# Two decoder layers on one core: one common order of work for both batches instead of one order per map stage

## The diff under test

The lists of pairs that numbered the norms and turns are gone: the semaphores for variance, deviation, normalised and turned tokens exist per batch. A generator `plan()` gives one order of steps, and all engines walk through it. Stages (0, 0) and (0, 1) have the same company as before, but batch 0's `after0` beside (0, 1) ends at step 28. From there its remaining steps run one at a time, with two steps of batch 1's `after0` beside each, up to step 40 of batch 1. Then stage (1, 0) runs beside batch 1's preparation, whose tiles are now six steps apart, and stage (1, 1) beside `after1` of batch 0 as before. So that both batches can be under way, batch 1 takes PSUM banks 0 and 1 up to `PREP` and other buffers for its mixture (the two rows of `KP0` for `RA` and `RB`, its own parts of `exl`, `shl`, `oh`). The padded turns go through two banks, keys in one and queries in the other, instead of four. The zeroing of `QP0` ahead of the preparation moves from DVE to POOL, to the first step of stage (0, 1).

```diff
 LAST_STEP = STEPS - QSTEPS + TAKE_AT
-NORMS = [(0, 0), (0, 1)] + [(k, b) for b in (0, 1) for k in (1, 2, 3, 4)] + \
-        [(k, b) for b in (0, 1) for k in (5, 6)] + [(7, 0), (7, 1)]
-TURNS = [(0, 0), (0, 1)] + [(k, b) for b in (0, 1) for k in (1, 2)] + [(3, 0), (3, 1)]
 TURN_LATER, MAX_STEPS = 5, STEPS + 1
 OUT0, LN1, ADD1, NORM2, TURN1, INNER, EXPS, GATED, UP = 0, 6, 6, 11, 13, 17, 19, 22, 27
 LN3, ADD3, NORM4, TURN2, PREP = 28, 30, 33, 39, 41
-AFTER0 = PREP + TB + 2
+APART = (1, 6)
+NORM_AT, PARTS_AT, LOW_AT, TURN_AT = (1, 1), (1, 2), (2, 3), (2, 5)
+AFTER0 = tuple(PREP + (TB - 1) * APART[b] + TURN_AT[b] + 1 for b in range(B))
 OUT1, LN5, ADD5, NORM6, TURN3, ROUTE, ROUTED_EXP = 0, 3, 8, 14, 15, 16, 19
 AFTER1 = ROUTED_EXP + 1
+def plan():
+    def beside(l, b, stage, b2, first, last):
+        for step in range(max(LAST_STEP + 1, last - first)):
+            if step <= LAST_STEP:
+                yield "attend", l, b, step
+            if first + step < last:
+                yield stage, 0, b2, first + step
+    yield from beside(0, 0, "maxima", 1, 0, MAX_STEPS)
+    yield from beside(0, 1, "after0", 0, 0, MEET)
+    for step in range(max(AFTER0[0] - MEET, -(-PREP // PACE))):
+        if MEET + step < AFTER0[0]:
+            yield "after0", 0, 0, MEET + step
+        for late in range(PACE * step, min(PACE * (step + 1), PREP)):
+            yield "after0", 0, 1, late
+    yield from beside(1, 0, "after0", 1, PREP, AFTER0[1])
+    yield from beside(1, 1, "after1", 0, 0, AFTER1)
+    for step in range(AFTER1):
+        yield "after1", 0, 1, step
+MEET, PACE = LAST_STEP + 1, 2
 SHARED_AT = {OUT1 + TB: (0, 1), ROUTE + 1: (2,)}
 SILU_AT = {NORM6: (0, 1), ROUTED_EXP: (2,)}
...
+            i, rest = divmod(step - PREP - at, APART[b])
+            return i if not rest and 0 <= i < TB else None
+        def after0_bank(b, step):
+            return 0 if b and step < PREP else 6
+        def project_banks(b, i):
+            return (6, 7) if b or i % 2 == 0 else (4, 5)
+        def padded_banks(b):
+            return (6, 7) if b else (2, 3)
         def map_of(l, n):
...
-            attend(0, 1, lambda step: after0(0, step), AFTER0)
-            attend(1, 0, lambda step: after0(1, step), AFTER0)
-            attend(1, 1, None, 0)
+            def attend(l, b, step):
+                if (l, b, step) == (0, 1, 0):
+                    pool.wait_ge(s_rqps, 2 * TB)
+                    pool.memset(QP0[:, :, :, :], 0.0).then_inc(s_zero, 1)
+                if step < STEPS:
+                    keep_past(l, b, step)
+            for stage, l, b, step in plan():
+                if stage == "attend":
+                    attend(l, b, step)
+                elif stage == "after0":
+                    after0(b, step)
...
-                for step in range(max(LAST_STEP + 1, steps)):
-                    if step < STEPS:
-                        scores(l, b, step)
-                    if weighs_at(step):
-                        weigh(l, b, *weighs_at(step))
-                    if step < steps:
-                        beside(step)
+            def attend(l, b, step):
+                if step == 0 and l == 0 and b == 1:
+                    pe.wait_ge(s_rq, 2 * TB)
+                if step == 0 and l == 1:
+                    pe.wait_ge(s_tev, 2 * NT + 2 * TB * (b + 1))
+                    pe.wait_ge(s_tevk, 2 * TB * (b + 1))
+                    pe.wait_ge(s_ve, TB * (b + 1))
+                if step == 0 and l == 1 and b == 0:
+                    pe.wait_ge(s_xt[1], 3)
+                if step < STEPS:
+                    scores(l, b, step)
+                if weighs_at(step):
+                    weigh(l, b, *weighs_at(step))
             def max_beside(step):
...
@@ -661,88 +710,107 @@
             def after0(b, step):
+                lo, hi_ = after0_bank(b, step), after0_bank(b, step) + 1
                 for r in range(TB // 2):
                     tiles, at, n = (2 * r, 2 * r + 1), OUT0 + 3 * r, b * TB // 2 + r
                     if step == at:
                         if r == 0:
                             pe.wait_ge(s_pve, 4 * (b + 1))
+                            if b:
+                                pe.wait_ge(s_p, 2 * STEPS)
...
                 if step == TURN2:
-                    turn_tokens(2, b, 6)
-                i = step - PREP
-                if 0 <= i < TB:
+                    turn_tokens(2, b, lo)
+                i = prep_tile(b, step, 0)
+                if i is not None:
                     c = b * TB + i
                     if i == 0:
                         pe.wait_ge(s_w1, 16)
-                        pe.wait_ge(s_xt, turn_no(2, b))
-                    if i == 1:
-                        pe.wait_ge(s_pve, 4 * (b + 2))
-                    if i >= 2:
+                        pe.wait_ge(s_xt[b], 3)
+                    if b == 0 and i == 1:
+                        pe.wait_ge(s_pve, 8)
+                    if b == 0 and i >= 2:
                         pe.wait_ge(s_qkve1, c - 1)
                         pe.wait_ge(s_ve, c - 1)
-                    project(b, i, bank(6 - 2 * (i % 2)), bank(7 - 2 * (i % 2)))
-                i = step - PREP - 2
-                if 0 <= i < TB:
+                    if b:
+                        pe.wait_ge(s_qkve1, c)
+                        pe.wait_ge(s_ve, c)
+                    if b and i:
+                        pe.wait_ge(s_tevk, 2 * c)
+                        pe.wait_ge(s_tev, 2 * NT + 2 * c)
+                    qk, v = project_banks(b, i)
+                    project(b, i, bank(qk), bank(v))
+                i = prep_tile(b, step, TURN_AT[b])
+                if i is not None:
                     c = b * TB + i
                     pe.wait_ge(s_pad, NT + c + 1)
                     pe.wait_ge(s_hi2, c + 1)
-                    for n, (q, g0) in enumerate(tunits(1)):
-                        if i == 0:
-                            pe.wait_ge(s_p, (b + 2) * STEPS)
-                        elif q:
-                            pe.wait_ge(s_tev, 2 * NT + 2 * (c - 1) + n - 1)
-                        else:
-                            pe.wait_ge(s_tevk, 2 * (c - 1) + n + 1)
+                    if b:
+                        pe.wait_ge(s_qkve1, c + 1)
+                        pe.wait_ge(s_ve, c + 1)
+                    elif i == 0:
+                        pe.wait_ge(s_p, 2 * STEPS)
+                    for half in range(2):
+                        if c or half:
+                            pe.wait_ge(s_tevk, 2 * c + half)
                         for g in range(4):
-                            mm = pe.transpose(bank(n)[:, g * P:(g + 1) * P],
-                                              QKP1[:, c % 2, q, (g0 + g) * P:(g0 + g + 1) * P], ident[:, :])
+                            mm = pe.transpose(bank(padded_banks(b)[0])[:, g * P:(g + 1) * P],
+                                              QKP1[:, c % 2, 0, (4 * half + g) * P:(4 * half + g + 1) * P], ident[:, :])
+                        mm.then_inc(s_tps, 1)
+                        if c or half:
...
@@ -826,20 +895,15 @@
             pe.wait_ge(s_ld, 64)
             pe.wait_ge(s_rq, TB)
             pe.wait_ge(s_mrd, len(MUNITS))
-            attend(0, 0, max_beside, MAX_STEPS)
-            pe.wait_ge(s_rq, 2 * TB)
-            attend(0, 1, lambda step: after0(0, step), AFTER0)
-            pe.wait_ge(s_tev, 2 * NT + 2 * TB)
-            pe.wait_ge(s_tevk, 2 * TB)
-            pe.wait_ge(s_ve, TB)
-            attend(1, 0, lambda step: after0(1, step), AFTER0)
-            pe.wait_ge(s_tev, 2 * NT + 2 * NT)
-            pe.wait_ge(s_tevk, 2 * NT)
-            pe.wait_ge(s_ve, NT)
-            attend(1, 1, lambda step: after1(0, step), AFTER1)
-            for step in range(AFTER1):
-                after1(1, step)
+            for stage, l, b, step in plan():
+                if stage == "attend":
+                    attend(l, b, step)
+                elif stage == "maxima":
+                    max_beside(step)
+                elif stage == "after0":
+                    after0(b, step)
+                else:
+                    after1(b, step)
             pe.wait_ge(s_oh, B)
             for c in range(NT):
...
+                    if c == 0:
+                        sc.wait_ge(s_zero, 1)
+                    if c >= 2:
+                        sc.wait_ge(s_tps, 2 * NT + 4 * (c - 1))
+                    high_parts1(sc, did, *parts1(c))
+                i = prep_tile(b, step, NORM_AT[b])
+                if i is not None:
                     c = b * TB + i
-                    for n in (2, 3):
-                        store_padded(b, i, 2 * NT + 4 * c + n, *tunits(1)[n], bank(n))
+                    sc.wait_ge(s_ss, c + 1)
+                    root(ss[:, c % 2, :], rs1[:, c % 2, :], eps_sb[:, 1:2], s_rs1)
+                i = prep_tile(b, step, 0)
+                if i is not None:
+                    c = b * TB + i
+                    sc.wait_ge(s_qkv, NT + c + 1)
```

(107 more changed lines are left out.)

158 lines of the change are left out of this document (60 added, 98 removed).

## What the kernel has to compute

```python
x = x + _layernorm(_L0_attn_ref(_layernorm(x), ...))   # RMS norm, q/k/v with biases, rope, 16 heads of 16
x = x + _layernorm(_L0_ffn_ref(_layernorm(x), ...))    # 8 experts of 16, top 2, all computed and gated
x = x + _layernorm(_L1_attn_ref(_layernorm(x), ...))   # 8 heads, two maps each, y1 - lam * y2
x = x + _layernorm(_L1_ffn_ref(_layernorm(x), ...))    # 64 experts of 64, top 4, and 2 shared experts
# layer 1's attention
q1 = _rotary(_rms_norm(q[..., 0, :])); q2 = _rotary(_rms_norm(q[..., 1, :]))   # same for k1, k2
y = _causal_attn(q1, k1, v, scale) - lam * _causal_attn(q2, k2, v, scale)
```

## Where the time went without the edit

| | us |
|---|---|
| time, median of 3 (lowest, highest) | 669.81 (667.31, 670.12) |
| the profiled execution's own time | 668.47 |
| its span in the trace | 666.5 |
| busy: PE, PE weight load, DVE, ACT, POOL | 489.6, 310.2, 339.2, 226.2, 181.0 |

### Profiler output for the unedited kernel

How to read it: one execution, slowest core, us unless ns; L and a number is a source line. 1 busy time by engine, 2 the same in 40 slices (tenths; PEclk the granted TensorE clock), 3 DMA queues, 4 the chain that set the end, 5 groups by cost and what they waited for, 6 DMA issues and landing times.

```text
span 666.5 us, 8777 instructions
## 1 busy us (share of the span) xinstructions
PE 489.6 (73%) x2581; PEld 310.2 (47%) x2581; DVE 339.2 (51%) x1149; ACT 226.2 (34%) x461; POOL 181.0 (27%) x276
## 2 busy tenths in 40 slices
PE   2777778887886377788385958775768999998630
PEld 1444434433443245335154524442346888886330
DVE  5354685454344672513535145159604666663635
ACT  2231124332464163545134654242022334430311
POOL 5110002111232021321003221011074555513752
PEclk9887665555977598986778876778567999999875
DMA  6000010000000000000000200597034555534332
GB/s 195 16 1 1 0 48 0 1 0 1 0 1 1 0 1 0 17 1 0 1 0 1 96 0 1 184 386 250 0 83 118 163 165 161 161 117 128 108 97 78
DMA packets 29846, 43.08 MB, mean 65 GB/s; under 512 B 3568, under 2 KB 20976, under 8 KB 29808
## 3 DMA queue, kind: packets, MB, share of 16 engines
q1 hardware_dynamic: 25200, 30.00, 13.3%
q0 software_dynamic: 4608, 12.59, 7.4%
HBM read 32.09 MB, written 10.49 MB: 64 GB/s over the span
## 4 chain that ended last, share of the span: by engine, by line
PE 54%; DVE 16%; issue 10%; ACT 8%; POOL 6%; DMA 3%; another core or an unknown queue 2%; POOLq 0%; SPq 0%; DVEq 0%; ACTq 0%
PE PSUM L620 10%; PE PSUM L913 9%; PE PSUM L593 6%; PE PSUM L567 5%; PE PSUM L903 4%; PE PSUM L744 3%; POOL QP L549 3%; PE PSUM L634 3%; DVE st L1189 2%; PE PSUM L894 2%; DVE H L1199 2%; PE PSUM L560 2%; PE PSUM L780 2%; PE PSUM L570 1%
## 5 line engine op out<-in xcount | busy, mean ns | idle before, releaser
L1004 ACT ACTIVATE PR<-PSUM 128x1024 f32<-128x1024 f32 (+1 forms) x96 | 82.0, 880 | 83.7 <-PE PSUM L634 83.5
L502 POOL TENSOR_SCALAR_AFFINE_SELECT PR<-PR 128x256 f32<-128x256 f32 x128 | 52.8, 428 | 184.3 <-ACT PR L1004 183.7
L1270 DVE CUSTOM_DVE_ANT_0 XN<-PSUM,XN 128x128 f32<-128x128 f32 (+3 forms) x128 | 56.7, 488 | 38.1 <-PE PSUM L593 37.7
L539 POOL DMA_INDIRECT QP<-tokens,tok_of x64 | 60.8, 950 | 41.3 <-PE PSUM L894 35.3
L913 PE MATMUL PSUM<-arena,QP 128*128 x256 | 70.1, 399 | 2.2 <-ACT QP L1152 2.2
L620 PE MATMUL PSUM<-PR,VA 128*32 128x256 f32 (+3 forms) x512 | 60.7, 571 | 12.2 <-DVE XT L1319 9.8
L593 PE MATMUL PSUM<-KTr,QT 32*128 32x128 f32 (+3 forms) x128 | 53.7, 585 | 13.2 <-DVE mx L1270 9.3
L634 PE MATMUL PSUM<-QT,KTr 32*128 32x384 f32 (+7 forms) x256 | 53.1, 452 | 12.8 <-ACT PR L1004 10.3
L913 PEld LDWEIGHTS PSUM<-arena,QP 128*128 128x128 f32 x256 | 50.9, 201 | 9.9 <-issue 2.8
L371 POOL TENSOR_TENSOR QP<-QK,QP 128x128 f32<-128x128 f32 (+1 forms) x16 | 9.4, 590 | 150.6 <-ACT QP L364 80.3
L593 PEld LDWEIGHTS PSUM<-KTr,QT 32*128 32x128 f32 x128 | 28.8, 264 | 42.8 <-DVE mx L1270 27.1
(11 more groups left out here) (235 smaller groups left out, 818.6 us busy)
## 6 DMA issues: line engine op xcount, KB each, us to landing
arena<-in_wgu SPq DMA_DIRECT2D x4, 2048.0 KB, 15.7
expert_outputs<-QP SPq DMA_DIRECT2D x64, 128.0 KB
arena<-in_wd SPq DMA_DIRECT2D x2, 2048.0 KB, 16.8
wq_sb<-in_wqkv SPq DMA_DIRECT2D x2, 768.0 KB, 5.4
X<-in_x SPq DMA_DIRECT2D x2, 512.0 KB, 4.4
QP<-in_wsgu SPq DMA_DIRECT2D x1, 1024.0 KB, 5.2
tokens<-XN SPq DMA_DIRECT2D x2, 512.0 KB, 13.2
QP<-tokens,tok_of POOLq DMA_INDIRECT x64
```

Source lines behind the costliest of these rows:

```text
L502: ins = pool.affine_select(diag, diag, [[0, 2], [1, P]], ALU.is_ge, 0.0, base=0, channel_multiplier=-1)
L539: pool.indirect_dma_start(out=XG[:, i % U, :], out_offset=None, in_=h_dram, in_offset=bass.IndirectOffsetOnAxis(ap=tok_of[:, i:i + 1], axis=0)
L1004: did(sc.activation(PR[:, n % PSLOTS, 2 * half:2 * half + 2, 0:WIDTH[chunk]], PSUM[:, 2 * half:2 * half + 2, 0:WIDTH[chunk]], ACT.Exp, sca ...
L1270: did(dv.tensor_tensor_reduce(MSK[m % 2][:, 0:nk], o[:, 0:nk], MASKQ[:, S - nk:S], op0=ALU.add, op1=ALU.max, scale=1.0, scalar=NEG, accum_ ...
```

## Measured

Change in run time: +0.68%.

The changed kernel takes 673.36 us (672.67 to 676.59) against 669.63 us (667.31 to 670.87): a ratio of 1.0068, 95% interval 1.005 to 1.0086. It is slower by 0.7%. The profiled execution took 673.07 us, with a span of 671.2 us.

What follows compares the result with a forecast made beforehand. One batch's chain, not an engine, was taken to bound this part: 94 solo us become 83 woven us, the maps stay at 62 us, and 11 us less a 2 us allowance saves 9 us, giving 661 us (range 646 to 675).

Steps and rivals of the forecast that it cites:

- The woven stretch, 83 us: Both batches' solo stretches (94 us) become one woven stretch of 14 + 9 + 22 + 34 + 4 = 83 us, saving 11 us.
- 34 + 4 us: Later part of the weave: batch 0's turn and preparation 34 us, batch 1's last norms pushing in about 4 us.
- 14 + 9 + 22 = 45 us: First part of the weave, batch 1: output projection 14 us, norms 9, turning, routing and softmax 22; batch 0's norms hide there.
- 62 us again: Layer 1's maps of batch 0: lost and gained TensorE work about equal, spread evenly, so 62 us as before.
- Zeroing on GpSimd, 2 us: Allowance of 2 us, priced by no row, for zeroing moved to GpSimd ahead of batch 1's masks.
- The way to the slower side: Chains in the same queues hardly overlap: weave 100 us, maps held up by late tiles 66 us, kernel 680 us; slower 0.19.

## Review

### Why the prediction was wrong

The forecast was 661 us, 9 us less than before. Each batch had a solo stretch, without maps beside it; the two (94 us) were to become one woven stretch of 83 us, in which the chains of both batches run step by step in turn. The stage behind it, layer 1's maps of batch 0, was to stay at 62 us, and 2 us were allowed for a zeroing. Measured were 673.4 us, 3.7 more than before. Two steps failed.

The larger error is the map stage that was taken as unchanged: it grew by 12.0 us (59.8 to 71.9), more than the weave was to save. The second is the length of the weave, 92.6 us instead of 83. Two thirds of that error (6.5 of 9.6 us) come from the PSUM banks, which the sum left out: the change sends the padded turns of each tile through two banks instead of four. With four banks for batch 0 again, in the same new order, the weave took 86.1 us and the kernel 667.2 us, 6.2 us less than the changed kernel. The same two banks, put into the old order, made it 674.9 us against 662.3 us with four. So the main cause of the kernel being slower than before, and not level with it, is the two banks; that nothing would be gained with four banks either (157.5 us from the up projection to stage (1, 1), 156.4 us before) is the map stage.

- *The woven stretch, 83 us.* It took 92.6 us. The forecast counted which engine work remains and what waits for what, but not the buffers. Its term for batch 0's turn and preparation, 34 + 4 us, measured 42.7 us. With two banks the second half of a tile's turns waits until VectorE has copied the first half's keys out, and that copy stands in VectorE's queue behind the next tile's work: TensorE waited 6.0 us for it. With four banks that wait was gone and this part took 36.2 us, 2 us less than the term. The banks need not have been given up: while both batches are under way, banks 2 to 5 are free of batch 1, and the run with four banks only put all of batch 0's projections into 6 and 7.
- *The first part of it, 14 + 9 + 22 = 45 us.* It took 49.8 us. Batch 1's output projection took 23.0 us (214.66 to 237.66) instead of 14. With nothing beside it, it took 17.8 us at a granted clock of 0.60, against 14 us beside maps at 1.00; the other 5 us come in the weave, where batch 0's norms, which were to hide there, stand ahead of batch 1's adds in VectorE's queue. Over the whole first part TensorE was busy for half of the time and was granted 0.62 of its clock; eight matmuls of the output projection took 3.79 us instead of 2.01. The norms took 9.5 us (9 forecast), and turning, routing and softmax 17.3 us instead of 22. The Trainium skill's page "TensorE: Matmul & The Clock Gate", section "HAM oscillation — how this bites in real kernels", describes matmul groups that are cut by waits falling back to the lower clock; the trace agrees, 0.62 here against 0.91 in the dense map stage.
- *The map stage "62 us again", because TensorE's work would be about the same.* It took 71.9 us. TensorE was busy there for 54.5 us, against 48.7 us before: added up by source line, the work beside the maps came to 22.0 us (four projections and 64 turns) where the early steps had been 17.7, and the maps' own matmuls took 36.3 instead of 34.0 us. With half of the projections' matmuls left out TensorE was busy for 7.1 us less and the stage 7.4 us shorter; moving copies off ScalarE did nothing (71.5 us). So beside these maps TensorE's time counts about one for one. The other half of the 12.0 us is idle time of TensorE, 17.4 instead of 11.2 us: its waits for exponentials rose from 1.9 to 6.6 us, and 2.4 us went to waits for the shared banks. Why the exponentials come later is open; ScalarE was busy for 37.8 us in the stage, against 28.6 before.
- *Zeroing on GpSimd, 2 us.* No run shows this cost: the stage with it takes 50.2 us, 50.1 before, with GpSimd busy for 16.8 instead of 13.4 us.
- *The rest of the kernel.* It was taken as unchanged. It is 4.5 us shorter in the two traces, at a higher granted clock, and this hides half of the 8 us that the change loses.
- *The way to the slower side* was 680 us: two chains that hinder each other in the same queues (100 us woven) and maps held up by late tiles (66 us). The sum of these two is close to the 164.4 us measured, by luck: the weave was shorter and was held up mainly by the banks, and the map stage was longer, through TensorE's work and waits for exponentials. Chains that hinder each other in VectorE's queue are there, in batch 1's output projection.

What the order alone is worth: with four banks for batch 0 the new order needs 157.5 us from the up projection to stage (1, 1), the old order 156.4 us before and 156.5 us with four banks and the change's other edits (semaphores per batch, zeroing on GpSimd); so it gains nothing. A run with nothing overlapped tells why. By its pieces the new order hides 54 us (22.5 in the weave and 31.5 in the map stage); the old one hid 33 us (batch 1's steps up to its up projection took 45.9 us alone, 267.80 to 313.71, the maps 47.0 us, and together 59.8 us before). But what is hidden has grown: batch 1's preparation, built to fit between maps with one pair of banks, takes 56.4 us by itself, where the kernel before did its projections and turns in some 34 us. Open is what the shared banks cost in the map stage beyond the waits that are seen, since moving half of the turns forward only exchanged the wait for one on GpSimd (71.4 us).

### What to carry to other kernels

Before two chains are woven, list what each needs of PSUM: if one must give up its second pair of banks, add the time from write to copied out, with the queue of the engine that copies, for each tile. Work put beside a stage in which TensorE is busy most of the time is not free: add its TensorE time to the stage, and expect some waiting on top (here 5.8 us of TensorE time and 6.2 us of idle time). And when a gain is hidden behind other edits, run the old order with those edits, then take them back one by one: it parts order from side effects.

### What the runs showed of the hardware

The clock that TensorE is granted differs between executions of one and the same program. Of 13 executions of the kernel before on one chip, three took 662.1 to 663.5 us at a mean granted clock of 0.801 to 0.803, ten took 667.9 to 672.0 us at 0.782 to 0.792. The trace of before and that of the old order with four banks come to stage (1, 1) within 0.2 us of each other (369.85 and 369.98 us) and differ by 6 us behind it, where they do the same work in the same order. In stage (1, 1) the last 64 weighing matmuls took 6.11 us before, at a granted clock of 0.74, and 4.55 us in the changed kernel, at 1.00:

```profile
417.25 6.11 PE PSUM L620 x64
```

```profile
426.51 4.55 PE PSUM L664 x64
```

What decides which clock a program is granted there was not tried; it is worth 1.2% of the time here, more than the change that was measured. It may hang on the program too: all four executions of the old order with four banks had a mean clock of 0.800 to 0.807, and all eight of the kernel before in the same session 0.783 to 0.792.

A second pair of PSUM banks for batch 0's turns was worth 6.2 us here (673.4 against 667.2 us), and TensorE's wait of 6.0 us for the keys' bank was gone with it. The Trainium skill's page "TensorE: Matmul & The Clock Gate" reports, in its section "HAM oscillation — how this bites in real kernels", a kernel that gained nothing further from a second PSUM buffer; here the measurement differs. In this kernel the copy that empties the bank stood behind other work in VectorE's queue; no run shows whether that is what makes the difference.
